# First mask's maxima behind the last query column; bias rows of expert tiles 0 and 1 in buffers apart from the slot maps

## The edit

The first four maxima leave query column 4 (two of them) and column 5 keeps a list of four, 0 to 3. The list of a block's last column is handled apart: its first entry stands behind the reciprocals and the conversion, the others behind the copy of the turned denominators. The bias rows of tile `i` go to buffer `(i + 2) % 4`, so that tiles 0 and 1 use the two buffers that do not overlap the maps. The wait for the score maps moves from the first bias gather to the third (`i == 2`), and the first bias gather stands ahead of the third row gather.

```diff
+        assert 2 * BW >= NS * P // 2 + NQ * NS * NTL // 2
+
+        def brow_of(i):
+            return BR[:, (i + 2) % BB, :]
...
-        MAX_J = {4: (0, 1), 5: (2, 3), 6: (16, 17), 7: (18, 19), 8: (20, 21), 9: (22, 23), 10: (24, 25), 11: (26, 27)}
+        MAX_J = {5: range(4), 6: (16, 17), 7: (18, 19), 8: (20, 21), 9: (22, 23), 10: (24, 25), 11: (26, 27)}
...
                 if i >= BB:
                     pool.wait_ge(s_y_ready, i - BB + 1)
-                g.indirect_dma_start(out=BR[:, i % BB, :], out_offset=None, in_=fb_d,
+                if i == 2:
+                    pool.wait_ge(s_map_psum, 2)
+                g.indirect_dma_start(out=brow_of(i), out_offset=None, in_=fb_d,
...
-            for i in range(3):
+            for i in range(2):
                 rows_gather(i)
             pool.wait_ge(s_slots_ready, 2)
             pool.wait_ge(s_row_in, 80)
-            pool.wait_ge(s_map_psum, 2)
-            for i in range(2):
-                bias_gather(i)
+            bias_gather(0)
+            rows_gather(2)
+            bias_gather(1)
             pool.wait_ge(s_x2_out, 16 * NT)
...
-                V.scalar_tensor_tensor(Hp, ps[2 + i % 2][:, 0:HID], 1 / UP, BR[:, i % BB, 0:HID], ALU.mult, ALU.add).then_inc(s_hp_ready, 1)
+                V.scalar_tensor_tensor(Hp, ps[2 + i % 2][:, 0:HID], 1 / UP, brow_of(i)[:, 0:HID], ALU.mult, ALU.add).then_inc(s_hp_ready, 1)
```

More of the change, by code:

```diff
@@ L1937, in _ @@
                     dve.wait_ge(sums_out[i % 2], 16 * (i // 2))
-                link(V.scalar_tensor_tensor(yb.rearrange("p (a n) -> p a n", a=2), Y, 1 / UP, BR[:, i % BB, HID:BW].rearrange("p (a n) -> p a n", a=2), ALU.mult, ALU.add))
+                link(V.scalar_tensor_tensor(yb.rearrange("p (a n) -> p a n", a=2), Y, 1 / UP, brow_of(i)[:, HID:BW].rearrange("p (a n) -> p a n", a=2), ALU.mult, ALU.add))
                 V.tensor_scalar(yb, yb, score[:, 1, i:i + 1], None, ALU.mult).then_inc(s_y_ready, 1)
```

## The program it belongs to

```python
e = leaky_relu(s_src[src] + s_dst[dst], 0.2)
emax = segment_max(e, dst)                      # the maxima
ee = exp(e - emax[dst])
alpha = ee / segment_sum(ee, dst)[dst]
out = segment_sum(alpha[:, :, None] * h[src], dst)
...
q, k = elu(heads(x @ Wq + bq)) + 1, elu(heads(x @ Wk + bk)) + 1
z = 1.0 / einsum('bhld,bhd->bhl', q, k.sum(axis=2))
normed = einsum('bhld,bhde->bhle', q, einsum('bhnd,bhne->bhde', k, v)) * z[..., None]
...
scores, idx = top_k(x @ Wg + bg, 2)
h = gelu(einsum('td,edh->eth', x, W1) + b1[:, None, :])
y = einsum('eth,ehd->etd', h, W2) + b2[:, None, :]
out = einsum('te,etd->td', comb, y)
```

## Where the time went without the edit

| | us |
|---|---|
| time, median of 3 runs | 987.81 (987.56 to 989.25) |
| profiled execution's own time | 990.63 |
| its span | 988.9 |
| TensorE matmul busy | 921.2 (93%) |
| VectorE busy | 753.5 (76%) |
| ScalarE busy | 355.2 (36%) |
| GpSimd busy | 127.2 (13%) |
| maxima, line 1502, 40 of them | 58.3 busy, 5.3 idle before them |

### Profiler output for the unedited kernel

How to read it: one execution, slowest core, us unless ns; L and a number is a source line. 1 busy time by engine, 2 the same in 40 slices (tenths; PEclk the granted TensorE clock), 3 DMA queues, 4 the chain that set the end, 5 groups by cost and what they waited for, 6 DMA issues and landing times.

```text
span 988.9 us, 17421 instructions
## 1 busy us (share of the span) xinstructions
PE 921.2 (93%) x6467; PEld 679.0 (69%) x6469; DVE 753.5 (76%) x1703; ACT 355.2 (36%) x474; POOL 127.2 (13%) x147
## 2 busy tenths in 40 slices
PE   6899999999998999999999999669998799999994
PEld 6667766666655565567699999468866566666662
DVE  7888999996966787795799997799989544444442
ACT  5751121313254224323245553135547232222220
POOL 3400000000010000000000000000010245545431
PEclk9999999999999999999999999879998899999997
DMA  9611121263458384476693100044085578777850
GB/s 326 195 41 49 49 96 49 81 242 145 145 202 275 123 276 150 147 256 213 228 384 156 54 1 1 0 162 174 27 311 208 215 211 189 188 190 185 210 133 0
DMA packets 61468, 155.45 MB, mean 157 GB/s; under 512 B 11956, under 2 KB 31286, under 8 KB 58442
## 3 DMA queue, kind: packets, MB, share of 16 engines
q1 hardware_dynamic: 47034, 112.32, 32.1%
q0 software_dynamic: 9936, 34.23, 13.9%
q10 hardware_dynamic: 4416, 7.78, 2.1%
HBM read 108.34 MB, written 48.94 MB: 159 GB/s over the span
## 4 chain that ended last, share of the span: by engine, by line
PE 71%; DVE 19%; DMA 3%; issue 3%; ACT 2%; DVEq 1%; SPq 0%; POOLq 0%; ACTq 0%; POOL 0%
PE PS L1949 47%; PE PS L2238 14%; PE PS L2050 3%; DVE arena L1686 3%; DVE arena L1515 3%; DVE arena L1521 2%; PE PS L2412 2%; DVE arena L1340 1%; PE PS L2061 1%; DMA arena<-as_d 1%; PE PS L2427 1%; DVE arena L1405 1%; PE PS L2131 1%; PE PS L2118 1%; DMA arena<-in_L_ffn_bg_dram 1%
## 5 line engine op out<-in xcount | busy, mean ns | idle before, releaser
L1949 PE MATMUL PS<-arena 128*128 128x384 f16 (+7 forms) x3396 | 564.1, 322 | 6.5 <-DVE arena L1939 3.0
L1949 PEld LDWEIGHTS PS<-arena 128*128 128x128 f16 (+2 forms) x3396 | 320.0, 99 | 211.6 <-issue 11.0
L2238 PE MATMUL PS<-arena 128*128 128x193 f32 (+1 forms) x1200 | 179.5, 311 | 4.6 <-DVE arena L1521 3.9
L2238 PEld LDWEIGHTS PS<-arena 128*128 128x128 f32 x1200 | 176.6, 191 | 7.6 <-DVE arena L1521 6.2
L1119 ACT ACTIVATE arena<-arena,AS 128x1250 f32<-128x1250 f32 x60 | 80.3, 1339 | 83.9 <-DVE arena L1515 83.7
L1515 DVE SCALAR_TENSOR_TENSOR arena<-arena,AS 128x1250 f32<-128x1250 f32 x60 | 90.5, 1509 | 0.0
L1521 DVE SCALAR_TENSOR_TENSOR arena<-arena 128x1250 f32<-128x1250 f32 x60 | 87.2, 1453 | 2.7 <-PE PS L2238 2.5
L1405 DVE TENSOR_SCALAR arena<-arena 128x240 f16<-128x240 f16 x324 | 89.1, 275 | 0.0
L1404 DVE TENSOR_SCALAR arena<-arena 128x128 f16<-128x128 f16 x324 | 80.1, 247 | 0.1
L1938 DVE SCALAR_TENSOR_TENSOR arena<-PS,arena 128x768 f32<-128x768 f32 x27 | 25.8, 957 | 64.0 <-PE PS L1949 64.0
L1229 ACT ACTIVATE arena<-PS 128x1536 f16<-128x1536 f16 x27 | 39.2, 1450 | 75.1 <-PE PS L2412 75.1
(11 more groups left out here) (272 smaller groups left out, 926.7 us busy)
## 6 DMA issues: line engine op xcount, KB each, us to landing
arena<-in_L_ffn_W_dram SPq DMA_DIRECT2D x48, 384.0 KB, 3.8
fr_d<-arena SPq DMA_DIRECT2D x48, 384.0 KB, 3.0
arena<-fr_d SPq DMA_DIRECT2D x16, 1152.0 KB, 14.3
arena<-in_x_dram SPq DMA_DIRECT2D x18, 384.0 KB, 5.6
arena<-rr_d SPq DMA_DIRECT2D x4, 1280.0 KB, 8.6
g_d<-arena SPq DMA_DIRECT2D x10, 388.0 KB, 2.4
acc_d<-arena SPq DMA_DIRECT2D x10, 384.0 KB, 2.9
xf_d<-arena ACTq DMA_DIRECT2D x10, 384.0 KB, 3.2
```

Of the source, the lines that this page charges most:

```text
L1949: m = T.matmul(out, left[i][x], right[i][y], start=first and i + r == 0, stop=last and 3 * i + r == n - 1)
L2238: m = T.matmul(ps[sum_bank(h, b)][:, r * (C + 1):(r + 1) * (C + 1)], (PT1 if deep == 3 else PT)[i % deep][:, d * P:(d + 1) * P], feats, st ...
```

## Timing with the edit

Run time stayed within half a per cent, down by 0.41%.

| | before | after |
|---|---|---|
| median of 14 runs each, us | 989.33 (987.38 to 991.25) | 985.27 (982.52 to 986.98) |
| ratio after to before | | 0.9959, 95% interval 0.9949 to 0.9969 |
| profiled execution: own time, span, us | 990.63, 988.9 | 986.57, 984.8 |
| TensorE matmul, VectorE busy, us | 921.2, 753.5 | 920.1, 753.8 |
| idle before the 40 maxima, us | 5.3 | 0.8 |

What follows compares the result with a forecast made beforehand. TensorE was taken to bound the chain of waits behind both places. 987.81 - 2.85 (query block) - 1.05 (bias rows) = 983.9, stated as 984.2 us for small losses further on; range 982.4 to 986.4.

Steps and rivals of the forecast that it cites:

- a loss of 1.67 us to a slow clock: Query block's second graph product, 4.76 us against 3.09: another 1.67 goes if the clock fell after TensorE's wait.
- VectorE was to give back 1.3 us: First z update: three maxima of 1.46 us stand before it instead of one, so VectorE limits later, giving back about 1.3.
- The wait of TensorE before the last column's denominators, 2.49 us, goes: End of first query block: the column's update runs from about 315.9, denominators follow the graph product at once, minus 2.49.
- The bias rows bring 1.05 us: Expert stage, tile 0: first bias gather, issued at least 2.75 us earlier, lands by 787.8, ahead of the product: minus 1.05.
- The third row gather slips by one gather of 0.94 us and is not missed: Expert stage: third row gather slips about 0.94 us; TensorE does not need it before tile 0's product ends.
- The gains last: Behind both places TensorE bounds the chain of waits, so the gains are expected to last.
- The 0.3 us kept for losses further on: Allowance for small losses after both places, taking the forecast from 983.9 to 984.2 us.
- The strongest way to the other side: Query stage: moved maxima hold z updates, cost 2.92, the 2.49 returns as a wait, only bias rows gain: 989.7; slower 0.04.

## Review

### Why the prediction came out as it did

The forecast was 984.2 us, 3.6 below the 987.81 that three runs of the kernel before had given. The 14 runs of it here have 989.33, and the change took 4.06 us off, to 985.27: the forecast gain is 0.5 us short, the forecast time 1.1 us low. That the sum came so near is in part luck, as two of its terms were off in opposite directions: a loss of 1.67 us to a slow clock was counted as saved in full, though it comes only in some executions, and VectorE was to give back 1.3 us, of which 0.5 came.

The main cause of the 4.06 us is the place of the first two maxima. They stood ahead of the last query column and waited 4.54 us there for the broadcast logit rows, and the column, the denominators and TensorE waited with them. With the maxima moved alone the kernel took 985.21 us against 990.07 (ratio 0.9943, 0.9922 to 0.9965), TensorE's wait of 2.49 us was gone, and the way from the first graph product to the long run of mixed products fell from 21.06 to 17.42 us, as with the whole change (17.43). That it was the landing of the rows and not the work of the maxima is shown by a kernel with the maxima moved and two equal instructions, which read data already there, in their old place: 17.42 us again. That the stage's time reaches the end is shown by more than doubling TensorE's wait, to 5.89 us, with two more such instructions behind the maxima in the old place: the way grew by 5.23 us and the kernel by 5.0 (3.2 to 7.0).

The bias rows are the smaller part. With them changed alone, and the maxima in the old place, the ratio was 0.9977 (0.9959 to 0.9995). The two parts by themselves come to 5.6 and 2.3 us by time, more than the whole; each interval is some 4 us wide, so the split below rests on the traces.

Point by point:

- **The wait of TensorE before the last column's denominators, 2.49 us, goes.** It did: the denominators follow the graph product at once.
- **Another 1.67 us goes if the clock had fallen behind the wait.** In the pair of traces it went: the graph product behind the denominators took 4.76 us before, most of it at a granted clock of 0.51, and 3.08 after, at 1.00. But it is not a fixed term, and the sum should have counted only a part of it. In the three traces with this wait (2.40 to 2.49 us), the product behind it took 4.76 and 4.66 us in two, and 3.09 in the third at a granted clock of 1.00. In the four traces in which TensorE did not wait, or all but 0.33 us of the wait was filled with spare products, it took 3.08 or 3.09 each time; behind a wait of 5.89 us it took 5.79. So the clock falls behind this wait in some executions and not in others, and the maxima's move is worth 3.6 us where it had fallen and 1.9 where it had not. How often it falls, three traces can't say, and what decides it no run shows. The spare products in the wait gave no gain in time that could be seen (ratio 0.9998, 0.9973 to 1.0022).
- **VectorE, with more maxima ahead of the z updates, gives back about 1.3 us.** This is the term that was most clearly off: 0.53 was given back (2.49 + 1.67, less the 3.63 by which the way became shorter), and 0.54 where the clock stayed full (the wait of 2.43 us with the bias rows changed alone, less the 1.89 by which the way was longer there than with the maxima moved alone). The 1.3 had no row of its own. The three maxima that now stand together do hold the z updates, until 329.06, but TensorE has graph products of its own up to 329.98 (the last one starts at 326.89 and takes 3.09), so that only short waits of 0.20 and 0.40 us for VectorE are left.
- **The bias rows bring 1.05 us.** VectorE's step, which adds the bias, stood 1.05 us behind tile 0's product before and 0.14 after; the way from the first row gather to tile 1's products became 0.87 shorter. The term is a mean and not a constant: in the five traces with the wait for the maps the step stood 0.59 to 2.38 us behind the product, 1.30 in the mean, by when the bias landed; in the three without it 0.13 to 0.29. That is an estimate of 1.1 us; the way from the first row gather to tile 1's products, 13.44 us in the mean of the five and 12.25 of the three, makes it 1.2. It can be more: where the step came 2.38 us late, TensorE stood still for 2.89 us, and tile 1's products behind that took 7.04 us at a granted clock of 0.82, where they took 6.01 in the other seven traces. By time, the bias rows alone gave 0.9977 (0.9959 to 0.9995), which holds it and can't fix its size.
- **The third row gather slips by one gather of 0.94 us and is not missed.** Against the first row gather it slipped by 1.25 us (3.25 to 4.50). With the whole change TensorE did not wait for it. With the bias rows changed alone it waited 0.46 us for it, and then found the activation of tile 0 ready, so the end saw nothing of it.
- **The gains last.** From the mixed products to the first row gather the two traces drift by 0.09 us, from tile 1's products to the last product by nothing. The 0.3 us kept for losses further on show in neither stretch.

The terms as the traces have them, 1.9 to 3.6 for the maxima and about 1.1 for the bias rows, add up to 3.0 to 4.7 us; the measured 4.06 lies between. The strongest way to the other side, that the moved maxima would cost their full 2.92 us, did not come: all but 0.53 us of it ran beside TensorE's products.

### What to carry to other kernels

An instruction that waits for a transfer holds everything behind it on its engine; before moving work for its length, look at what the trace says it waits for, since here 2.9 us of the same work in the same place was free once its data was there. Put it behind whatever another engine is waiting for, and check what it then holds up instead. A slow product behind a wait may be a matter of one execution: compare several traces before its length enters a sum.

### What the runs showed of the hardware

The granted clock fell behind equal waits in some executions and not in others. In the query stage that is the 4.76, 4.66 and 3.09 us behind waits of 2.49, 2.40 and 2.43. At the start of the expert tiles TensorE waits 2.20 to 2.37 us for the first rows in every trace; over the next 6 to 7 us the clock was 0.75, 0.76 and 0.75 in three traces, the kernels before and after among them, and 1.00 in five. The last product of the kernel, behind a wait of 2.95 us in the kernel before and in the kernel after alike, took 5.95 us in one (clock 0.50), 4.79 in the other (0.63) and 3.11 in all six experiments, behind waits of 2.95 or 2.96. Rows of the timeline of the kernel before show the two speeds: in the slow stretch of its last product the weight loads stand 0.32 us apart (972.67, 972.99, 973.31), where 18 products of 384 columns in 3.09 us are 0.17 each.

The Trainium skill, "TensorE: Matmul & The Clock Gate", section "Wait — 56ns, not 53.3ns?", puts back-to-back products at their columns divided by 1.2 GHz, or by 2.4 GHz and some 2.5 ns, at the two clocks; for 384 columns that makes an estimate of 320 and 162.5 ns, and this case's rows, 0.32 and 0.17 us, agree. In its section "What's actually happening" the same page of the Trainium skill says, of the products at a kernel's start, that the number of slow ones differs between runs of one kernel. The 4.76, 4.66 and 3.09 us are such a difference behind one and the same wait in the middle of a kernel.

The landing of a gather varied too. The first bias gather of the kernels with the old wait kept VectorE's step back by 0.59 to 2.38 us, with the same instructions at that place; from the gather's start to that step it took 4.48 to 6.13 us.
